# x tiles three and four issued by GpSimd, every low half of W_lin made by GpSimd, tile three rounded in two parts

## What was changed

SyncE no longer issues x tiles three and four (`load_x0(2)`, `load_x0(3)`); GpSimd does, right after it has made the identity and ahead of the rest of its constants. GpSimd also makes the low half of chunk 0 of W_lin, which VectorE made, and ScalarE rounds chunk 2, which VectorE rounded. TensorE takes its first products in another order, with the products against the low half of chunk 0 later. ScalarE rounds tile three in two parts, the first 128 columns and the rest, and TensorE starts on it after the first part.

```diff
--- before.py
+++ after.py
@@ -184,6 +184,7 @@
         x_shifted = sem("x_shifted")
         x_normed = sem("x_normed")
         xturn_mm = sem("xturn_mm")
+        xturn_chunk = sem("xturn_chunk")
         xturn_hi = sem("xturn_hi")
         xturn_lo = sem("xturn_lo")
 
@@ -267,11 +268,8 @@
 
             load_x0(0)
             load_x0(1)
-            load_lin0(0)
-            load_lin0(1)
-            load_x0(2)
-            load_lin0(2)
-            load_x0(3)
+            for c in range(CH):
+                load_lin0(c)
             load_raw(1)
             load_raw(2)
             for b in range(GROUP):
@@ -415,35 +413,36 @@
                                      w[ws][:, 0, LIN, c, :], start=start, stop=stop)
 
                 pe.wait_ge(lin0_hi[0], 1)
-                wait_hT(0, HI, 0)
-                product(0, HI, HI, 0, start=True)
-                pe.wait_ge(lin0_lo[0], 1)
-                product(0, HI, LO, 0)
-                wait_hT(0, HI, 1)
-                product(1, HI, HI, 0, start=True)
-                product(1, HI, LO, 0)
+                for b in range(2):
+                    wait_hT(0, HI, b)
+                    product(b, HI, HI, 0, start=True)
                 wait_hT(0, LO, 0)
                 product(0, LO, HI, 0)
                 pe.wait_ge(lin0_hi[1], 1)
-                product(0, HI, HI, 1)
-                product(1, HI, HI, 1)
+                for b in range(2):
+                    product(b, HI, HI, 1)
                 product(0, LO, HI, 1)
+                pe.wait_ge(lin0_lo[0], 1)
+                for b in range(2):
+                    product(b, HI, LO, 0)
                 wait_hT(0, LO, 1)
-                product(1, LO, HI, 0)
-                product(1, LO, HI, 1)
+                for c in range(2):
+                    product(1, LO, HI, c)
                 pe.wait_ge(lin0_lo[1], 1)
                 for b in range(2):
                     product(b, HI, LO, 1)
                 pe.wait_ge(lin0_hi[2], 1)
                 for b in range(2):
                     product(b, HI, HI, 2)
+                x_turn(0, 2)
                 for b in range(2):
                     product(b, LO, HI, 2)
-                x_turn(0, 2)
-
+
+                pe.wait_ge(xturn_chunk, 1)
+                product(2, HI, HI, 0, start=True)
                 wait_hT(0, HI, 2)
-                for c in range(CH):
-                    product(2, HI, HI, c, start=(c == 0))
+                for c in range(1, CH):
+                    product(2, HI, HI, c)
                 pe.wait_ge(lin0_lo[2], 1)
                 for b in range(2):
                     product(b, HI, LO, 2, stop=True).then_inc(linear_mm, 1)
@@ -603,6 +602,15 @@
                                x_turn_bank(g, b)[:, 0:H].rearrange("p (c s) -> p c s", c=CH),
                                ACT.Relu).then_inc(xturn_hi, 1)
 
+            def x_turn_in_parts(b):
+
+                act.wait_ge(xturn_mm, b + 1)
+                own = slice(b * S, (b + 1) * S)
+                act.activation(hT[0][HI][:, 0, own], x_turn_bank(0, b)[:, 0:S], ACT.Relu).then_inc(xturn_chunk, 1)
+                act.activation(hT[0][HI][:, 1:CH, own],
+                               x_turn_bank(0, b)[:, S:H].rearrange("p (c s) -> p c s", c=CH - 1),
+                               ACT.Relu).then_inc(xturn_hi, 1)
+
             def x_square_root(g, first, end):
                 act.wait_ge(x_moments, GROUP * g + end)
                 act.activation(x_root[:, g, first:end], x_mv[:, g, first:end, 1], ACT.Sqrt,
@@ -694,8 +702,9 @@
             x_turn(0, 0)
             x_turn(0, 1)
             first_linear_weight(1)
+            first_linear_weight(2)
             x_square_root(0, 2, 3)
-            x_turn(0, 2)
+            x_turn_in_parts(2)
             x_square_root(0, 3, 4)
             x_turn(0, 3)
             weight(1)
@@ -825,11 +834,6 @@
                 dve.wait_ge(lin0_loaded[c], 16)
                 dve.tensor_copy(w[HI][:, 0, LIN, c], w_raw[:, 0, c]).then_inc(lin0_hi[c], 1)
 
-            def first_linear_weight(c):
-                dve.wait_ge(lin0_hi[c], 1)
-                dve.tensor_tensor(w[LO][:, 0, LIN, c], w_raw[:, 0, c], w[HI][:, 0, LIN, c].bitcast(f32),
-                                  ALU.subtract).then_inc(lin0_lo[c], 1)
-
             def x_statistics(g, b):
                 if g == 0:
                     dve.wait_ge(x0_loaded[b], 16)
@@ -1037,12 +1041,10 @@
             x_reciprocal(0, 1, 2, 2)
             x_normalise(1)
             first_linear_high(0)
-            first_linear_weight(0)
             x_turn(0, 0)
             x_turn(0, 1)
             x_statistics(0, 2)
             x_moment(0, 2)
-            first_linear_high(2)
             x_reciprocal(0, 2, 3, 3)
             x_normalise(2)
             x_statistics(0, 3)
@@ -1214,6 +1216,8 @@
                 pool.wait_ge(const_base, 1)
                 pool.affine_select(out=ident[:, :], in_=ident[:, :], compare_op=ALU.not_equal, fill=1.0,
                                    base=0, pattern=[[-1, 128]], channel_multiplier=1).then_inc(const_ready, 1)
+                for b in range(2, GROUP):
+                    pool.dma_start(x_in[0][:, b, :], x_g[0][:, b]).then_inc(x0_loaded[b], 16)
                 pool.memset(h_lin[HI][:, :, H:HW].bitcast(f32), 0.0).then_inc(const_base, 1)
                 pool.memset(tri[:, :], 1.0).then_inc(const_base, 1)
                 pool.memset(lower[:, :], 1.0).then_inc(const_base, 1)
@@ -1259,6 +1263,7 @@
                                        ALU.add).then_inc(out_done_pool, 1)
 
             setup()
+            first_linear_weight(0)
             first_linear_weight(1)
             pool.wait_ge(x_normed, 3)
             first_linear_weight(2)
```

## The program it belongs to

```python
h = relu(layernorm(x))                                # eps 1e-5, no affine
for l in range(2):
    u_left  = einsum('bih,bjh->bij', h, h @ W_left[l].T)  / sqrt(384)
    u_right = einsum('bih,bjh->bij', h, h @ W_right[l].T) / sqrt(384)
    u = u_left on and above the diagonal, u_right below it
    e = exp(u) * adj
    attention = e / (sum(e, axis=2) + 1e-10)
    h_lin = h @ W_lin[l].T + b_lin[l]
    ctx = attention @ h_lin
    h = relu((ctx - mean) / (std_ddof1 + 1e-3) * ln_a[l] + ln_b[l])
return x + h
```

## Where the time went without the edit

| what | value |
|---|---|
| time, three runs | 123.63, 123.63 and 136.62 us, median 123.63 |
| the profiled execution's own time | 123.7 us |
| its span, core 7 | 122.0 us (cores: 121.5 to 122.0) |
| TensorE busy | 113.3 us, 93% |
| VectorE busy | 93.7 us, 77% |
| ScalarE busy | 62.0 us, 51% |
| GpSimd busy | 10.6 us, 9% |

### Profiler output for the unedited kernel

One profiled execution on the slowest core, in us unless ns is written; L12 is line 12 of the kernel. 1 busy time (PEld: TensorE's weight loads), 2 busy tenths in 40 slices (PEclk: granted clock), 3 DMA queues, 4 the chain that ended last, 5 costly groups with the idle time before them and its releaser, 6 DMA issues.

```text
span 122.0 us, 1891 instructions; the slowest of 8 cores (121.5 to 122.0 us)
## 1 busy us (share of the span) xinstructions
PE 113.3 (93%) x676; PEld 103.3 (85%) x676; DVE 93.7 (77%) x224; ACT 62.0 (51%) x130; POOL 10.6 (9%) x29
## 2 busy tenths in 40 slices
PE   6978999999999999999999999999999999999900
PEld 6957988878988887999988888999999999999700
DVE  0876488989976669775899999645969989687890
ACT  4143548495938315747436557537566223732640
POOL 6033000000000030000000020000001200010070
PEclk9999999999999999999999999999999999999995
DMA  3899976988920000000000000000000030300023
GB/s 102 193 247 336 263 165 108 305 103 103 291 73 3 5 0 0 0 0 0 0 5 0 0 0 0 0 0 5 0 0 3 0 134 0 129 0 0 34 95 129
DMA packets 8328, 8.63 MB, mean 71 GB/s; under 512 B 1280, under 2 KB 8320, under 8 KB 8320
## 3 DMA queue, kind: packets, MB, share of 16 engines
q1 hardware_dynamic: 8032, 8.33, 26.7%
q10 hardware_dynamic: 288, 0.20, 0.5%
HBM read 6.95 MB, written 1.57 MB: 70 GB/s over the span
## 4 chain that ended last, share of the span: by engine, by line
PE 85%; DMA 4%; DVE 4%; ACT 2%; issue 1%; SPq 1%; POOL 1%
PE bank L364 41%; PE bank L406 16%; PE bank L463 13%; PE bank L522 6%; DMA w_raw<-_L_gnn_W_lin_turned_dram 4%; PE bank L414 4%; PE bank L331 2%; PE bank L314 2%; SPq L258 1%; ACT e_full L672 1%; DVE bank L1016 1%; DVE u_sum L922 0%; DVE em_full L929 0%; DVE w L830 0%; POOL c_root L1238 0%
## 5 line engine op out<-in xcount | busy, mean ns | idle before, releaser
L364 PE MATMUL bank<-hT,w 128*128 128x512 f32 (+1 forms) x270 | 53.4, 350 | 0.0
L364 PEld LDWEIGHTS bank<-hT,w 128*128 128x128 f32 x270 | 43.3, 188 | 6.4
L639 ACT ACTIVATE nT<-bank 128x512 fp32r<-128x512 f32 (+1 forms) x30 | 15.2, 510 | 16.2 <-PE bank L364 16.1
L406 PE MATMUL bank<-w,hT 128*128 128x384 f32 x117 | 22.4, 340 | 0.0
L879 DVE TENSOR_TENSOR nT<-bank,nT 128x512 fp32r<-128x512 f32 (+1 forms) x30 | 17.2, 578 | 4.8 <-ACT nT L639 4.3
L406 PEld LDWEIGHTS bank<-w,hT 128*128 128x128 f32 x117 | 19.9, 188 | 0.2 <-ACT hT L602 0.2
L463 PE MATMUL bank<-nT,hT 128*128 128x256 f32 x144 | 18.7, 284 | 0.0
L463 PEld LDWEIGHTS bank<-nT,hT 128*128 128x128 f32 x144 | 18.0, 191 | 0.1
L645 ACT ACTIVATE h_lin<-lin_full 128x384 fp32r<-128x384 f32 x15 | 7.7, 524 | 8.4 <-DVE lin_full L885 8.2
L522 PE MATMUL bank<-h_lin,expT 128*128 128x386 f32 (+1 forms) x48 | 10.2, 342 | 0.2 <-ACT h_lin L650 0.2
L885 DVE TENSOR_TENSOR lin_full<-bank,bias_row 128x384 f32<-128x384 f32 x15 | 8.2, 550 | 1.9 <-PE bank L406 1.9
(11 more groups left out here) (85 smaller groups left out, 121.3 us busy)
## 6 DMA issues: line engine op xcount, KB each, us to landing
x_in<-in_x_dram SPq DMA_DIRECT2D x8, 192.0 KB, 7.6
w_raw<-in_L_gnn_W_left_dram SPq DMA_DIRECT2D x2, 576.0 KB, 7.5
w_raw<-in_L_gnn_W_right_dram SPq DMA_DIRECT2D x2, 576.0 KB, 10.5
out_dram<-z SPq DMA_DIRECT2D x3, 384.0 KB, 2.8
w_raw<-_L_gnn_W_lin_turned_dram SPq DMA_DIRECT2D x3, 192.0 KB, 5.2
w_raw<-_L_gnn_W_lin_turned_dram SPq DMA_DIRECT2D x1, 576.0 KB, 14.1
adjT<-in_adj_turned_dram SPq DMA_DIRECT2D x2, 256.0 KB, 6.7
adj_in<-in_adj_dram SPq DMA_DIRECT2D x2, 256.0 KB, 9.6
```

Of the source, the lines that this page charges most:

```text
L364: mm = pe.matmul(project_bank(k, first, end), w[ws][:, layer, m, o, c * 128:(c + 1) * 128], hT[g][hs][:, o, first * S:end * S], start=(i = ...
L406: mm = pe.matmul(linear_bank(t, b)[:, 0:H], hT[g][hs][:, c, b * S:(b + 1) * S], w[ws][:, layer, LIN, c, :], start=(i == 0 and not own_bias ...
L639: act.activation(nT[HI][:, c, first:end, m, :], project_bank(k, first, end).rearrange("p (b i) -> p b i", i=S), ACT.Copy).then_inc(project ...
```

## Timing with the edit

Change in run time: +2.4%.

| kernel | time, median | against before, 95% interval |
|---|---|---|
| before | 123.63 us | |
| changed | 126.9 us (126.07 to 127.8) | 1.024 (1.0206 to 1.0274): slower |

The execution that was profiled took 126.07 us, the lowest of the seven; in other runs the slowest core spanned up to 126.1 us. The page after, of its slowest core, core 2: the span, TensorE, the granted clock and the DMA engines in 40 slices, the two queues that the loads use, and the chain by line.

A forecast was written before the change was run, and what follows sets the result against it. The prediction took TensorE to bound the kernel, busy for 113.3 of 122.0 us. From 123.63 us it took 1.0 us for two closed holes and added 0.4 us for later loads: 123.0 us, between 122.4 and 123.9 us.

The forecast's parts named there:

- That TensorE bounds the kernel, and that only the first 15 us change: Whole kernel: TensorE is busy 113.3 of 122.0 us, and the change acts only on the first 15 us.
- The first hole of 0.4 us: After one product TensorE waits for chunk 0's low half from VectorE; six products put ahead would close this 0.4 us.
- The second hole of 0.6 us: TensorE waits for rounded tile three; earlier statistics and rounding in two parts would hide most of this 0.6 us.
- a gain of 1.0 us in all: Both holes at the start, 0.4 + 0.6 us, give 1.0 us at most, which should reach the kernel's end.
- The price of the loads: Tiles issued by GpSimd load beside W_lin's chunks: chunk 0 up to 1 us later, 0.4 us taken as likely.
- The way to a slower kernel: Both tiles overtake chunk 0, or tile three arrives last: costs 2 us, ends at 124.6 us; slower by over 2%: 0.02.

## Review

### Why the prediction was wrong

**The main cause.** Issued by GpSimd, x tiles three and four load beside the three chunks of W_lin and not behind them. The second chunk, chunk 1, needed after three products, then lands at up to 9.29 us; TensorE stands still for 0.5 to 1.6 us on four of the eight cores in the profiled execution, and there its granted clock falls to 0.50, the lower level of 1.2 GHz, at the wait or within 1 us behind it. The eleven products that follow take 3.3 to 3.7 us instead of 2.18 us, and these cores span 123.8 to 124.3 us, while the other four, at a full clock, span 121.8 to 122.3 us (before: 121.5 to 122.0 us). With the issue moved alone the kernel took 126.3 us; with all loads back on SyncE and the rest of the change kept, 123.6 us; with the changed loads, but TensorE's waits filled by products whose results are not used, 125.2 us at a full clock. With the two tiles on SyncE's queue behind the three chunks it took 124.0 us, so it is the second queue that delays chunk 1 and not the new order of the chunks.

**That TensorE bounds the kernel, and that only the first 15 us change:** right. Behind the start the matmuls are as busy as before (53.4 us in the largest group and 22.4 us in the next, both before and after), and a delay of the start goes to the end nearly whole: the product that starts tile four came 2.68 us later on the slowest core (16.71 against 14.03 us), its span was 2.3 us longer. On core 2 in both kernels it was 2.93 us and 2.7 us.

**The first hole of 0.4 us, behind the first product:** closed as predicted. The low half made by GpSimd takes 1.0 us and is not waited for. But of the six products that the new order puts ahead of it, three need chunk 1. TensorE gets to the wait for chunk 1 after three products, before after five, which at about 0.2 us a product makes that wait some 0.4 us longer (an estimate), and the prediction had no such wait.

**The second hole of 0.6 us, at tile three, and so a gain of 1.0 us in all:** this step failed. It let VectorE, freed of 0.56 us, start the statistics of tile three at about 8.1 in place of 8.63 us, with no look at when the tile is there, nor at ScalarE's list, which got longer. With all loads back on SyncE and the rest of the change kept, VectorE on the slowest core waited 0.69 us for the tile's load and started at 8.63 us, as before. ScalarE now rounds the third chunk ahead of the tile's root and waits for that chunk's load to do so; this added 0.1 us there, and 0.5 us on another core where the tile was early. The tile was turned at 10.60 us, before at 10.56 us, TensorE waited ahead of the turn in place of behind it, and the kernel took 123.6 us, ratio 1.001 (0.9987 to 1.0033), so the reordering is worth nothing. A core which got both loads early gained 0.9 us, but the slowest of eight sets the time.

**The price of the loads, 0.4 us and at most 1 us for chunk 0:** this is the step that turned the sign. Its mechanism, a tile beside the chunks, was right, and so, roughly, was its size for chunk 0: VectorE rounded that 0.3 us later on the slowest core and 0.6 us later in the mean of the eight, and the first product came 0.3 us later in the mean. But it stopped at chunk 0 and priced a delay alone. Chunk 1, behind it in the queue and also beside the two tiles, was rounded 1.9 us later on the slowest core (9.31 against 7.40 us) and 1.2 us later in the mean. As an estimate, the two tiles are 0.4 MB, which at the 274 GB/s measured from 7 to 9 us take about 1.4 us. And the sum held TensorE's clock fixed. A wait for a late load cost the 0.5 to 1.6 us of its own length and, on a core whose clock fell, 1.1 to 1.6 us more in the next eleven products alone. Keeping the clock up, by filling the waits, gave back 1.7 us of the 3.3 us that were lost (1.4 of 3.0 us with the changed kernel at 126.6 us). The rest is not small in every execution: with the issue moved alone, two cores at a full clock spanned 123.4 and 123.5 us.

**The way to a slower kernel, 124.6 us:** it named both tiles ahead of chunk 0 and a late tile three, and was given a chance of 0.02. It had the right mechanism but the wrong chunk, tile three was not late (its statistics began at 8.46 us on the slowest core, before at 8.63 us), and without the clock its sum did not reach 126.9 us. The range, 122.4 to 123.9 us, was drawn from one core of one execution. The wait for chunk 1 in the changed kernel differs by over 1 us from core to core, and the slowest core is the one that counts.

The page "TensorE: Matmul & The Clock Gate" of the Trainium skill, section "HAM oscillation — how this bites in real kernels", describes a kernel whose waits for loads take TensorE to the half clock again and again. The traces here agree on the cause: the clock fell at a wait for a load, and did not fall where the same wait was filled with products. They differ in the length: the page draws waits of about 3 to 5 us, while here a wait of 0.5 to 1.6 us, with others of up to 0.9 us ahead of it, was enough on four of eight cores, and the measurement decides.

**What stays open.** The length of the wait doesn't say alone which core falls: one core with waits of 1.05 and 0.85 us kept the full clock, another with 0.90 and 0.54 us lost it. With the issue moved alone, a core with a wait of 1.38 us kept it, and one with waits of 0.40 and 0.77 us lost it. No run here separates what decides this. In other runs of the changed kernel the slowest core had a span of up to 126.1 us at a mean clock of 0.959, against 124.3 us at 0.982 in the traced one, so the stretch at the lower clock was probably longer there; these were not traced.

### What to carry to other kernels

A load moved to another engine's queue doesn't come sooner for nothing: while the DMA engines are full it takes its bandwidth from the loads ahead of it in the first queue, so price the delay of every load that is then in flight, and above all of the second and third. Where TensorE waits in an early stage, count the wait and what the half clock would cost behind it, on the slowest core. When an engine is relieved of work, check whether its next input is there any sooner, and in the list of the engine that takes the work over what now stands behind it.

### What the runs showed of the hardware

- On four of eight cores a wait of TensorE of 0.5 to 1.6 us, with others of up to 0.9 us ahead of it, took the granted clock to 0.50, during the wait or less than 1 us after its end, for the whole of the stretch from 11 to 13 us on the slowest core and parts of those beside it. On it, the clock was back at 1.00 from 15 us on, with no filling.
- ScalarE's queue was no gentler than GpSimd's: 127.6 us with the tiles issued there, 126.9 us with GpSimd's. Its issues begin at 0.94 us, GpSimd's at 1.78 us, so the two are not compared at the same moment; with ScalarE's even x tile two, which SyncE issued at about the same time, was taken 1.9 us later (6.00 against 4.13 us).
- The software queue moved its 0.39 MB in 128 packets, 3 KB each in the mean, where SyncE's queue moved 7.93 MB in 7744 packets, 1 KB each in the mean. Whether this gives it the larger share wasn't tried.
- GpSimd took 1.29 us for the two issues, during which nothing else of its list ran. This cost nothing here: after its constants it still waited 3.27 us for the first rounded chunk.
